# Head of a fused cross-attention and feed-forward kernel: three more products of ones, one low query part and one value piece moved, slot 5 stacked

**Profile.** The page is one execution under the profiler, slowest core; times in us unless marked ns, Lnnn a source line. Parts: engine busy times, 40 slices in busy tenths (PEclk is TensorE's granted clock), DMA queues, the critical chain, the costliest instruction groups (busy, mean ns, idle before and its releaser), DMA issues.

```text
span 247.1 us, 6580 instructions
## 1 busy us (share of the span) xinstructions
PE 239.1 (97%) x2530; PEld 181.1 (73%) x2530; DVE 189.6 (77%) x480; ACT 190.9 (77%) x477; POOL 184.4 (75%) x226
## 2 busy tenths in 40 slices
PE   8989999999999999999999999999999999999982
PEld 7556677777777887777777877777877877878872
DVE  2298888988888879778888679887788678866545
ACT  2479888998999668999699668999699668996520
POOL 2738899998999586988589674955588764955952
PEclk9999999999999999999999999999999999999999
DMA  6990100040000010000001100000000000000000
GB/s 140 269 228 3 24 3 0 3 97 3 3 0 3 11 27 0 3 0 3 3 0 26 29 3 3 3 0 3 3 1 3 21 3 0 5 0 3 3 21 21
DMA packets 6414, 5.98 MB, mean 24 GB/s; under 512 B 688, under 2 KB 5232, under 8 KB 6384
## 3 DMA queue, kind: packets, MB, share of 16 engines
q1 hardware_dynamic: 5424, 4.07, 6.8%
q0 software_dynamic: 560, 1.11, 2.1%
q10 hardware_dynamic: 400, 0.39, 0.8%
HBM read 3.93 MB, written 0.52 MB: 18 GB/s over the span
## 4 chain that ended last, share of the span: by engine, by line
PE 88%; DVE 3%; DMA 2%; ACT 2%; POOL 2%; issue 1%; POOLq 0%; ACTq 0%; DVEq 0%
PE pv_bank L892 23%; PE score_bank L862 17%; PE ptr_lo L879 12%; PE score_bank L900 5%; PE score_bank L796 4%; PE proj_bank L845 2%; DMA ctx_sb<-in_ctxT 2%; PE pv_bank L838 2%; PE proj_bank L833 2%; PE proj_bank L834 2%; PE pv_bank L839 2%; PE ptr_hi L879 2%; PE score_bank L797 2%; PE score_bank L798 2%; PE score_bank L923 1%
## 5 line engine op out<-in xcount | busy, mean ns | idle before, releaser
L315 POOL TENSOR_TENSOR probs<-probs,rden 128x512 f32<-128x512 f32 x125 | 127.6, 1042 | 43.6 <-DVE rden L636 40.2
L482 ACT ACTIVATE probs<-score_bank,negmax 128x512 f32<-128x512 f32 x128 | 88.1, 689 | 10.9 <-DVE negmax L631 6.3
L631 DVE TENSOR_REDUCE negmax<-score_bank 128x1 f32<-128x512 f32 x128 | 84.5, 682 | 5.8 <-PE score_bank L862 5.6
L892 PE MATMUL pv_bank<-probsT,values 128*64 128x256 f32 x496 | 60.3, 385 | 0.0
L488 ACT ACTIVATE probsT<-ptr_lo 128x512 f32<-128x512 f32 x63 | 37.4, 594 | 22.7 <-PE ptr_lo L879 22.1
L646 DVE COPY probsT<-ptr_hi 128x512 f32<-128x512 f32 x63 | 43.0, 682 | 13.7 <-PE ptr_hi L879 13.6
L879 PEld LDWEIGHTS ptr_lo<-ident,probs 64*128 64x128 f32 x504 | 38.2, 139 | 16.8 <-issue 12.4
L892 PEld LDWEIGHTS pv_bank<-probsT,values 128*64 128x64 f32 x496 | 32.9, 136 | 15.5
L879 PE MATMUL ptr_lo<-ident,probs 64*128 64x64 f32 x504 | 42.7, 225 | 1.5 <-ACT values L478 0.9
L879 PE MATMUL ptr_hi<-ident,probs 64*128 64x64 f32 x504 | 43.0, 225 | 0.0
L879 PEld LDWEIGHTS ptr_hi<-ident,probs 64*128 64x128 f32 x504 | 38.2, 139 | 0.8
(11 more groups left out here) (191 smaller groups left out, 394.8 us busy)
## 6 DMA issues: line engine op xcount, KB each, us to landing
ctx_sb<-in_ctxT SPq DMA_DIRECT2D x1, 576.0 KB, 9.7
wo_sb<-in_Wo SPq DMA_DIRECT2D x1, 512.0 KB, 9.5
w_sb<-in_w SPq DMA_DIRECT2D x2, 256.0 KB, 7.9
wv_sb<-in_Wv SPq DMA_DIRECT2D x2, 192.0 KB, 6.2
x_sb<-in_x SPq DMA_DIRECT2D x1, 384.0 KB, 8.3
ctx_hi<-ctx_hi POOLq DMA_DIRECT2D x3, 128.0 KB, 2.4
out<-out_sb SPq DMA_DIRECT2D x3, 128.0 KB, 1.8
wq_sb<-in_Wq SPq DMA_DIRECT2D x1, 256.0 KB, 6.7
```

The costliest lines, as they stand in the source:

```text
L315: nc.gpsimd.tensor_tensor(probs[:, u % 2, i, :], probs[:, u % 2, i, :], rden[:, u % 2, i:i + 1].to_broadcast([P, NK]), ALU.mult).then_inc( ...
L482: nc.scalar.activation(probs[:, u % 2, i, :], score_bank[i][:, :], ACT.Exp, bias=negmax[:, u % 2, i:i + 1], accum_out=den[:, u % 2, i:i + ...
L631: nc.vector.tensor_reduce(negmax[:, u % 2, i:i + 1], score_bank[i][:, :], AX_X, ALU.max, negate=True).then_inc(maxed, 1)
L892: ins = nc.tensor.matmul(pv_bank[cols(h, DH), 0:NQ], values[:, kt, c:c + DH], probsT[:, u % 2, h, kt, :], start=(kt == 0), stop=(kt == KT ...
```

**Old kernel.**

- median of 3 runs: 247.47 us
- the profiled execution's own time: 248.9 us
- its span: 247.1 us
- TensorE busy: 239.1 us (97%)
- VectorE busy: 189.6 us (77%)
- ScalarE busy: 190.9 us (77%)
- GpSimd busy: 184.4 us (75%)
- chain that ended last: TensorE 88%, VectorE 3%, DMA 2%, ScalarE 2%, GpSimd 2%, issue 1%

**Reference program.**

```python
xn = layernorm(x)                               # no gain, no bias
q, k, v = xn @ Wq, ctx @ Wk, ctx @ Wv           # split into 16 heads of 64
attn = softmax(q @ k.T / 8) @ v                 # per head
x = x + attn @ Wo + bo
t = layernorm(x)
h = relu(t @ w1[0] + b1[0]);  t = t + h @ w2[0] + b2[0]
out = x + layernorm(t) * gamma + beta
```

**Modification.** Three products of ones are issued behind the transposition of x. The second low query part is made ahead of the maxima of unit 0. The second value piece goes to pv_bank (which that query part empties) and not to ptr_lo, and ScalarE copies it after the first transposed probabilities. Slot 5 is stacked as well, for which GpSimd moves the rows of the context and of the value weights one unit earlier and normalises x of batch 1 one unit later.

```diff
-        FIRST_STACKED = 6
+        FIRST_STACKED = 5
@@ GpSimd, the loop over the units
                 if u == 4:
-                    normalise_x(1)
-                if u == 5:
                     shift_ctx(1)
                     shift_wv()
+                if u == 5:
+                    normalise_x(1)
@@ ScalarE
             exp_tile(0, 2)
-            keep_values(1, 0, 1, ptr_lo)
             exp_tile(0, 3)
...
                 if not behind:
                     keep_transposed(u, 0)
+                if u == 0:
+                    keep_values(1, 0, 1)
@@ VectorE
             keep_k_lo(1, ptr_lo)
+            keep_q_lo(1, pv_bank)
             row_max(0, 0)
...
             row_max(0, 3)
-            keep_q_lo(1, pv_bank)
@@ TensorE
             transpose_x(0)
+            for _ in range(3):
+                nc.tensor.matmul(score_bank[3][:, 0:P], ones[:, :], ones[:, :], start=True, stop=True)
...
             project_k(2)
-            pe.wait_ge(k_lo_made, 2)
-            value_piece(0, 0, 1, ptr_lo)
+            pe.wait_ge(q_lo_made, 2)
+            value_piece(0, 0, 1, pv_bank)
...
                 if u == 0:
-                    pe.wait_ge(v_kept, 2)
+                    pe.wait_ge(k_lo_made, 2)
+                    pe.wait_ge(v_kept, 1)
```

**Forecast.** TensorE was taken to set the pace in the first 11 us and from about 25 us, a VectorE, ScalarE and GpSimd chain between; -1.1 + 0.2 - 0.15, about -1.0 us, gave 246.7 us, range 245.7 to 248.2.

**After the run.** New time over old: 0.9967, so close to no change.

| | before | after |
|---|---|---|
| median of 22 runs each | 247.86 us | 247.09 us |
| lowest and highest | 246.99 and 251.11 us | 246.74 and 247.62 us |
| the profiled execution's own time | 248.9 us | 246.97 us |
| its span | 247.1 us | 245.2 us |
| TensorE busy | 239.1 us | 237.3 us |

The ratio is 0.9967 with an interval of 0.9954 to 0.998: the change makes the kernel faster by 0.33%, or 0.8 us. The two profiled executions differ by 1.9 us of span, more than twice that. So part of what the two traces show is not the change. Of the 22 runs before, six took 248.5 us or more; of the 22 after, none did.

The account below looks back on a forecast made before the run.

Parts of the forecast that it names:

- the main term: Start of the kernel: three more products of ones make TensorE's rate double three microseconds sooner; scores start about 1.1 us earlier.
- another with the wrong sign: Maxima of unit 0: the low query part moved ahead of them and the moved value copy together lose 0.2 us.
- the 4.4 us named: Start: the two key and two query products take 2.6 us in place of 4.4 if the rate doubles sooner.
- The two smaller readings: After the maxima: what follows hangs on the fourth exponential; the moved value copy (0.5 us) fills ScalarE's 0.66 us wait.
- The delay of the maxima: Unit 0: the second low query part, 0.42 us, goes ahead of the maxima, so the exponentials start 0.35 us later.
- Slot 5 saves 0.15 us: Slot 5: six products become four and one pair; one product of 0.23 us saved, less switching, 0.15 us.
- GpSimd's two jobs, put at equal length: Slot 5 stacking: the jobs that GpSimd swaps were claimed to be of equal length.

**Why the prediction was right, and where it was not.**

The forecast added up to about 1.0 us less and took 246.7 us, 0.8 below the 247.47 known then, with a range of 245.7 to 248.2. Measured were 247.09 us and a gain of 0.8 us. Direction, range and size came out, but by luck: the main term was wrong, and another with the wrong sign made up for most of it.

**The main cause of the gain is the second value piece's move to another bank, with its copy placed later: with only the order and the bank changed (low query part first, value piece in pv_bank, its copy later) the kernel gained 0.47 us.** In the old order the first transposition of probabilities wrote ptr_lo, and had to wait until the value piece made there was copied out. That piece came behind the key product of unit 2, and that product waited for GpSimd's last split of the key weights, which ended at 12.58 us in a trace in which TensorE's rate doubled early. So the first transposition started at 14.97 us there. With the piece in pv_bank it started at 14.21. From the context's arrival to the first product of probabilities with values the old order took 17.78 to 17.83 us in three such traces (slot 5 stacked, the low query part first, or the three products of ones added), the new order 17.27 to 17.30 us in three. Moving only the low query part ahead of the maxima changed nothing that shows (247.45 us against 247.44).

- *The three products of ones fill a 0.27 us gap, the rate doubles three microseconds sooner, and 1.1 us is gained.* This is the step that failed. The three products alone gave 247.52 us against 247.43, and the change without them kept 0.65 us of gain. The interval of the three products alone ends at a gain of 0.7 us, so a gain of 1.1 us is out; in its trace the rate had doubled early in any case, and the head took 17.83 us with the three products as it did without them. The 10.7 us at which the rate doubled in the profile before belonged to that one execution, not to the kernel. With the same head instructions, and a gap of 0.59 us, a second execution ran the first key product in 1.13 us rather than 2.07. The Trainium skill, TensorE: Matmul & The Clock Gate, Part 1, calls the number of slow products at the start of one and the same kernel "run-variable"; these two traces agree. (Also, the two key and two query products took 4.75 us in the profile before, from 6.55 us to the first scores at 11.30, and not the 4.4 us named; the 1.1 us follow from 4.75.)
- *The new order costs 0.2 us, since what follows hangs on the fourth exponential.* Wrong sign. That was read from a late execution, in which half-rate products had pushed the scores back so far that TensorE no longer waited for GpSimd's splits. Where the rate doubles early, the first transposition stands behind the value copy in the old order, and what follows hangs on that transposition; with the value piece in the other bank the kernel gained 0.47 us. The two smaller readings held: in the new order the chain does hang on the fourth exponential (at 14.91 us, with the order alone), and the moved copy fits into ScalarE's wait. The delay of the maxima was 0.22 us and not 0.35.
- *Slot 5 saves 0.15 us.* Right in mechanism; measured 0.21 us, from 6.61 to 6.40 us between the products with the values on either side. GpSimd's two jobs, put at equal length, took 2.4 us (normalising) and 2.1 us (moving the rows) in the profile before.

The terms measured alone, each in the medians and with an interval of half a microsecond or more to either side, are -0.47 us for order and bank, -0.21 for slot 5 and +0.09 for the three products of ones. The first two make -0.68, and the change without the three products measured -0.65. All three make -0.59, at the small end of what the measured ratio allows (0.9954 to 0.998, which is -1.1 to -0.5 us of 247.86).

What stays open is whether the three products make late executions rarer. Of the kernels with them and the first ten, one run of 34 took 248.5 us or more; of all kernels with the first ten alone, the kernel before among them, 15 of 119, but none of 12 with the order and bank alone and none of 12 with slot 5 alone. That is too few to tell. A trace exists of only one execution of each kernel, so it is only argued that the runs above 248.5 us were late for the same reason as the profiled one of before.

**What to carry to other kernels.**

Before a sum is built on one trace, compare that execution's own time with the median: here it was 248.9 us against 247.47, and the 1.4 us between them is of the size of the 1.1 us that the forecast's main term promised to win. A wait that such a trace shows as covered can be the one that sets the pace in the usual execution, so ask of each step what would come last if the stage ahead of it ran a microsecond or two sooner. A temporary result that only has to be ready later should not lie in a bank that the next step of the main chain writes: giving it a bank that is free at that time, with its copy later, was worth 0.47 us here and took no further product or copy.

**What the runs showed of the hardware that was not expected.**

The rate at which TensorE takes rows at the start changed by a factor of two between executions of the same instructions: the first key product took 2.07 us or 1.13 us, as at 1.2 or at 2.4 GHz. The granted clock in the profile's rows doesn't show it. Of the kernel without any product of ones, the busy times by stretch (start and end, length, then each engine's busy time with its count) read:

```profile
core 0: us, PE busy (x) PEld busy (x) DVE busy (x) ACT busy (x) POOL busy (x), PEclk, DMA share, GB/s
6.00:11.00 5.00, 4.83 (x9) 2.35 (x8) 1.06 (x2) 1.88 (x4) 3.67 (x5) 1.00 1.12 279
14.00:16.00 2.00, 2.00 (x9) 1.51 (x9) 1.93 (x7) 1.97 (x6) 0.00 (x0) 1.00 1.19 284
```

It is given as 1.00 in both, while the first holds 512-column products at half rate. Here only the durations of like instructions tell the rate.

The ten products of ones ahead of x, 4.63 us of work on nothing, were worth 2.6 us in the changed kernel: 249.42 us without any product of ones, 246.78 with the ten alone. In four of the six traces with early doubling they took 4.63 or 4.64 us, as in the late one. In these four TensorE stood idle for 0.31 to 0.61 us just ahead of the first key product, and that product still took no more than 1.13 us. So neither the length of the ten products nor the idle time behind them tells the early executions from the late one, which idled for 0.27 us; what does stays open.
